# Three output biases moved from TensorE into x, ahead of time, on GpSimd: a two-layer transformer kernel with hand-ordered steps

## The chip, the cores and the metric

The kernel runs on one core of a Trainium2 chip. The metric is the device time of one execution in microseconds (us). TensorE does the matrix products and the transposes, VectorE (DVE) and ScalarE (ACT) the elementwise work, GpSimd (POOL) a few small operations, and SyncE (SP) issues every DMA.

## The reference

The input is x [64, 128, 256], a condition vector per sample [64, 256] and a context [64, 128, 256], all fp32. Two layers follow each other. `ln` is a layer norm without weights.

```python
# layer 0, per sample; six of nine vectors modulate, three are gates, all from the condition
m = silu(cond) @ w_ada + b_ada          # sh_msa sc_msa g_msa sh_mca sc_mca g_mca sh_mlp sc_mlp g_mlp
h = ln(x) * (1 + sc_msa) + sh_msa
x = x + (self_attention(h) @ w_so + b_so) * g_msa          # 16 heads of 16, 128 keys
h = ln(x) * (1 + sc_mca) + sh_mca
x = x + (cross_attention(h, ctx) @ w_co + b_co) * g_mca    # top 16 of 128 keys only
h = ln(x) * (1 + sc_mlp) + sh_mlp
x = x + (silu(h @ w_m1[a]) * (h @ w_m1[b]) @ w_m2 + b_m2) * g_mlp
# layer 1
nx = layer_norm(x); evidence = softmax(nx Wq (ctx Wk)^T / 16) ctx Wv
combined = [nx, evidence, cond]; probs = softmax(combined @ router_W + router_b)
routed = sum over 3 experts of probs * (silu(combined @ e_w1 + e_b1) @ e_w2 + e_b2)
gate = sigmoid(silu(combined @ gate_w1 + gate_b1) @ gate_w2 + gate_b2)
out = x + gate * (routed @ out_w + out_b)
```

## The kernel before

Samples are handled in 16 groups of four. A program of rounds pipelines them: in round r the engines work on stage A (self and cross attention) of group r and on stage B (the MLP of layer 0 and all of layer 1) of the group before. Round 0 has stage A and the setup products ("folds") alone, rounds 1 to 15 have both, and a last round has stage B alone. Within stage A one step k works on two samples at once: the self attention of sample k+1 and the cross attention of sample k-1 (`PARTS`); a round has four such k.

The order of the work is written out by hand in tables, one list of step names for each engine: `FIRST` for round 0, `PLAN` for rounds 1 to 15, `LAST` for the end. Each engine goes through its list in order; semaphores join them. The steps that matter here:

- `norm.k` (DVE, L1530): normalises the x tiles into `xn` for two samples; it needs `rstd`, which POOL makes in `stats.k` (L744).
- `soft.k`, `pick.k`, `turn.k`, `values.u`, `invert.u`, `output.u`: the softmax over scores on DVE and ACT (top 16 by two rounds of max and match_replace), its transposes on TensorE, the products with V, and the reciprocal of the row sums, which POOL copies wide (L750).
- `project.k` (PE, L968 to L977): the attention outputs times `w_so` and `w_co` into one PSUM bank, four products of 256 columns for two samples, and ahead of each pair a *row product*: a bf16 matmul of a 0/1 matrix `row_of[:, row, :]` with `bias_parts` (L973), which writes the bias row (split into three bf16 parts) to all 128 partitions.
- `residual.k` (DVE, L1496 and L1501): that PSUM times `gate_a` (the gates of two samples, repeated over the partitions by a DMA from the DRAM tensor `gates`), plus x.
- `mlp_down.i` (PE, L1046 and L1050): hidden times `w_m2`, for each of the four samples one row product (L1046) and eight products. `residual_b` (DVE, L1602 and L1605) multiplies by `gate_b` and adds x into `x2`.
- `mlp_b.k` (DVE, L1591 and L1595), `lnb`, `normb` (DVE and POOL), `query` (PE, L1059), the experts (PE, L1107) and `mix` (PE, L1122, with the row product L1125, which stays).
- POOL `add` (L759): 128x256 fp32, adds x2 to the output tile.
- Setup: ACT drains the gate products into `gate_rows` (L1186), DVE adds `b_gate` (L1718), and all engines pass a barrier (`s_ready`, reached by PE, ACT, DVE and POOL). SP then stores `gate_rows` to DRAM (L607), issues five weight loads, waits for the store, and goes on with `stats.-1`, which loads the first gate (L640).

Of the kernel before, what the change touches and what calls it, by code (L numbers as in the profile page):

```python
# [6 lines left out]
F32 = mybir.dt.float32  # L7
# [29 lines left out]
R_GATE, R_SO, R_CO, R_M2 = range(E, E + 4)  # L37
R_MINUS = E + 4
N_ROWS = E + 5
# [17 lines left out]
PARTS = {"project": (-1, -3), "residual": (-1, -3), "stats": (-1, 1), "norm": (-1, 1), "turn_x": (-1, 1),  # L57
# [29 lines left out]
def valid(step, n):  # L87
# [4 lines left out]
    if name in ("soft", "pick", "turn"):  # L92
# [7 lines left out]
    [(s, m) for m in range(MC) for s in ("mlp_a", "mlp_b")]  # L100
# [11 lines left out]
        q2k2.6 turn.53 mlp_a.0 q1k1.6 mlp_b.0 v.6 mlp_a.1 scores.14 mlp_b.1 mlp_a.2 mlp_b.2 mlp_a.3 turn.54  # L112
        mlp_b.3 mlp_a.4 mlp_b.4 mlp_a.5 turn.55 mlp_b.5 values.13 turn.56 mlp_a.6 mlp_b.6 project.7 turn.57
        mlp_a.7 scores.15 mlp_b.7 turn.58 mlp_down.0 mlp_down.1 turn.59 mlp_down.2 mlp_down.3 mlp_down.4
        mlp_down.5 mlp_down.6 mlp_down.7 turn_ctx.7 turn_x.7 values.14 q1k1.7 q2k2.7 turn.60 turn_b.4 turn.61
        query.0 query.1 scores.16 match.0 turn_ctx.8 turn.62 v.7 turn.63 weights.0 values.15 evidence.0
# [1635 lines left out]
```

## Time and profile before

| | |
|---|---|
| median of 3 runs | 3323.91 us (3318.4 to 3326.94) |
| profiled execution, its own time | 3321.87 us |
| its span in the trace | 3320.1 us |
| PE busy | 3209.7 us, 97% |
| DVE busy | 2508.5 us, 76% |
| ACT busy | 2035.3 us, 61% |
| POOL busy | 191.6 us, 6% |
| mean granted TensorE clock | 0.993 |

Busy time of PE is the union of its matmuls, the share is of the span. PEld is the weight load, which overlaps the matmuls. "Idle before" is time in which an engine had nothing running just ahead of an instruction, with the releaser that ended it. A releaser is inferred from semaphore events.

### The profile page before, as it was taken

How to read it: one execution, taken by the hardware profiler on the slowest of the kernel's cores; microseconds unless marked ns; L12 is line 12 of the kernel's file. 1: busy time of each engine (PE TensorE's matmuls, PEld its weight loads, DVE VectorE, ACT ScalarE, POOL GpSimd, SP SyncE). 2: the span in 40 equal slices, each digit the busy share in tenths (PEclk: the TensorE clock that was granted, in tenths of full speed). 3: DMA queues.
4: the chain of work that ended last, by engine and by line, in shares of the span. 5: the costliest groups of instructions: out<-in, count | busy, mean ns of one | idle time of the engine just before them, and what ended most of it. 6: DMA issues, size and time to landing. Idle time of an engine off the chain costs nothing.

```text
span 3320.1 us, 61528 instructions
## 1 busy us (share of the span) xinstructions
PE 3209.7 (97%) x19225; PEld 2143.9 (65%) x19225; DVE 2508.5 (76%) x11822; ACT 2035.3 (61%) x6693; POOL 191.6 (6%) x315
## 2 busy tenths in 40 slices
PE   7879999999999999999999999999999999999989
PEld 5756665667666576765667666566766656676555
DVE  2988777878778787877868777787877878877732
ACT  4866657566575756657566665756657575665523
POOL 1000000000000000000000000000000000000000
PEclk9999999999999999999999999999999999999999
DMA  7111010111100000000010100011010101100000
GB/s 220 30 36 31 12 28 20 28 31 28 31 10 27 23 28 31 26 22 13 28 31 28 31 12 25 23 28 31 28 31 1 32 27 28 31 15 15 23 5 7
DMA packets 102867, 96.34 MB, mean 29 GB/s; under 512 B 17378, under 2 KB 97102, under 8 KB 102030
## 3 DMA queue, kind: packets, MB, share of 16 engines
q1 hardware_dynamic: 102542, 92.40, 9.4%
q8 instruction: 156, 2.56, 0.3%
q14 instruction: 169, 1.38, 0.1%
HBM read 75.39 MB, written 16.97 MB: 28 GB/s over the span
## 4 chain that ended last, share of the span: by engine, by line
PE 87%; ACT 6%; DVE 3%; issue 3%; SPq 1%; POOL 0%; DMA 0%; POOLq 0%; ACTq 0%; DVEq 0%
PE bank L1107 22%; PE bank L1036 14%; PE bank L1122 11%; PE bank L958 9%; PE bank L1050 7%; PE bank L918 6%; PE score L905 4%; PE bank L975 3%; PE bank L935 3%; PE bank L1059 2%; PE bank L941 1%; ACT kM L1293 1%; PE bank L983 1%; ACT probT L1259 1%; PE bank L1069 1%
## 5 line engine op out<-in xcount | busy, mean ns | idle before, releaser
L1250 ACT ACTIVATE prob<-score,neg_max 128x128 f32<-128x128 f32 x2048 | 654.9, 384 | 180.4 <-DVE neg_max L1446 130.4
L1259 ACT ACTIVATE probT<-bank 128x512 f32<-128x512 f32 x512 | 311.5, 608 | 311.2 <-PE bank L918 308.8
L1036 PE MATMUL bank<-hB,w_m 128*128 128x512 f32 x1024 | 468.4, 597 | 0.4 <-ACT hB L1229 0.4
L1107 PE MATMUL bank<-hB,w_e 128*128 128x512 f32 x768 | 362.7, 595 | 0.0
L1107 PE MATMUL bank<-xnb,w_e 128*128 128x512 f32 x768 | 361.2, 593 | 0.0
L1122 PE MATMUL bank<-w_e,hidden 128*128 128x256 f32 x1536 | 354.0, 382 | 4.5 <-ACT hB L1229 4.3
L918 PEld LDWEIGHTS bank<-ident,prob 128*128 128x128 f32 x2048 | 243.7, 141 | 147.9 <-issue 125.1
L918 PE MATMUL bank<-ident,prob 128*128 128x128 f32 x2048 | 312.6, 275 | 15.2 <-ACT probT L1259 9.5
L1122 PEld LDWEIGHTS bank<-w_e,hidden 128*128 128x128 f32 x1536 | 284.5, 190 | 51.5 <-ACT hB L1229 7.9
L1036 PEld LDWEIGHTS bank<-hB,w_m 128*128 128x128 f32 x1024 | 183.5, 190 | 196.0 <-issue 152.7
L1463 DVE SCALAR_TENSOR_TENSOR prob<-left,prob 128x128 f32<-128x128 f32 x1024 | 246.4, 295 | 81.5 <-ACT prob L1250 75.1
L1344 ACT ACTIVATE z<-bank,vectors 128x128 f32<-128x128 f32 x896 | 258.3, 388 | 68.0 <-PE bank L1107 59.9
L1443 DVE MATCH_REPLACE8 left<-top,score 128x128 f32<-128x128 f32 x1024 | 274.7, 277 | 0.0
L1430 DVE TENSOR_REDUCE rowmax<-score 128x4 f32<-128x512 f32 x256 | 174.2, 680 | 130.7 <-PE score L905 130.6
L1453 DVE MATCH_REPLACE8 left<-top,left 128x128 f32<-128x128 f32 x1024 | 270.8, 276 | 0.0
L1570 DVE SCALAR_TENSOR_TENSOR hidden<-th,z 128x512 f32<-128x512 f32 x224 | 152.5, 686 | 140.9 <-ACT th L1349 140.9
L1050 PE MATMUL bank<-w_m,hidden 128*128 128x256 f32 x1024 | 229.8, 379 | 0.0
L1440 DVE MAX8 top<-score 128x8 f32<-128x128 f32 x1024 | 225.1, 280 | 1.5
L1250 ACT ACTIVATION_READ_ACCUMULATOR prob<-score,neg_max 128x1 f32 x1024 | 225.6, 220 | 0.0
L1450 DVE MAX8 top<-left 128x8 f32<-128x128 f32 x1024 | 221.6, 278 | 0.0
L1107 PEld LDWEIGHTS bank<-xnb,w_e 128*128 128x128 f32 x768 | 136.7, 190 | 127.2 <-issue 127.2
L1107 PEld LDWEIGHTS bank<-hB,w_e 128*128 128x128 f32 x768 | 136.6, 190 | 124.9 <-issue 124.0
(207 smaller groups left out, 5234.8 us busy)
## 6 DMA issues: line engine op xcount, KB each, us to landing
gate_a<-gates SPq DMA_DIRECT2D x128, 128.0 KB, 3.4
ctx_a<-in_ctx SPq DMA_DIRECT2D x64, 128.0 KB, 2.1
ctxT_kept<-ctxT SPq DMA_DIRECT2D x64, 128.0 KB, 2.2
gate_b<-gates SPq DMA_DIRECT2D x16, 512.0 KB, 4.5
ctx_b<-in_ctx SPq DMA_DIRECT2D x16, 512.0 KB, 5.9
ctxT_b<-ctxT_kept SPq DMA_DIRECT2D x16, 512.0 KB, 6.4
out<-z SPq DMA_DIRECT2D x64, 128.0 KB, 1.7
x_late<-in_x SPq DMA_DIRECT2D x40, 128.0 KB, 3.4
```

The source lines that it names most:

```text
L918: last = nc.tensor.transpose(ps[:, j * P:(j + 1) * P], prob[:, quarter_of(k), j, :], ident[:, :])
L958: last = mm(o, a, b, start=i == 0, stop=i == len(pairs) - 1)
L1036: last = mm(ps[:, :], w_m1[:, kk, c0:c0 + P], hB[:, kk, :], start=kk == 0, stop=kk == KC - 1)
L1050: last = mm(o, hidden[:, kk, at:at + P], w_m2[:, kk, :], start=False, stop=kk == MC - 1)
L1107: last = mm(bank[b][:, :], w[:, k0 + kk, c0:c0 + P], source[:, kk, :], start=k0 + kk == 0, stop=k0 + kk == 2 * KC - 1)
L1122: last = mm(o, hidden[:, j, k * P:(k + 1) * P], w, start=j == chunks[0], stop=e < E and j == chunks[-1])
L1250: last = f_(prob[:, q, j, :], score[:, q, j, :], ACT.Exp, scale=float(D) ** -0.5, bias=neg_max[:, q, j:j + 1], **kw)
L1259: f_(probT[:, quarter_of(k), :, :].rearrange("p j n -> p (j n)"), ps[:, :], ACT.Copy).then_inc(d, 1)
L1344: last = f_(z[:, k % 2, b * P:(b + 1) * P], ps[:, b * P:(b + 1) * P], ACT.Identity, bias=vectors[:, now[0] - 1, EB + k, b:b + 1])
L1443: n[j] = step(v.match_replace(left[:, j, :], top1[:, j, :], s[:, j, :], GONE))
L1453: n[j] = step(v.match_replace(left[:, j, :], top2[:, j, :], left[:, j, :], GONE))
L1463: last = v.scalar_tensor_tensor(prob[:, q, j, :], left[:, j, :], GONE, prob[:, q, j, :], ALU.is_equal, ALU.mult, accum_out=p_sum[:, u % 2, ...
```

## The change

The row products of `b_so`, `b_co` and `b_m2` go (8 in the four `project` steps and 4 in `mlp_down` of a round; the one of `gate_b2` stays). Instead the products gate times bias are made once for all samples in setup, by GpSimd: `gate_rows` has six rows for each sample, the three gates and the three gates times bias; GpSimd also takes over the addition of `b_gate` from DVE. All six go to DRAM. In stage A a new step `shift.k` follows `norm.k`: SP loads the two products into `shift_a` (one buffer; the load waits for the `shift` before), and GpSimd adds them to the x tiles, two adds of 128x256; `residual.k` waits for the `shift` that belongs to its samples, which is that of two steps before. In stage B a step `shift_b` adds the product of the MLP gate for four samples to x in one add of 128x1024, after `normb.3`; `gate_b` first holds the product and, once `shift_b` is through, is loaded again with the gate. All step tables are new.

```diff
-R_GATE, R_SO, R_CO, R_M2 = range(E, E + 4)
+R_GATE = E
...
 PLAN = {
     "dve": """
-        soft.55 mlp_b.0 v.6 soft.56 mlp_b.1 pick.55 mlp_b.2 mlp_b.3 invert.13 mlp_b.4 soft.57 soft.58 mlp_b.5
-        output.13 pick.58 soft.59 mlp_b.6 soft.60 soft.61 mlp_b.7 pick.59 residual.7 soft.62 stats.7 invert.14
-        pick.62 norm.7 residual_b.0 residual_b.1 lnb.4 output.14 normb.4 soft.63 pick.63 invert.15 match.0
+        soft.55 mlp_b.0 pick.55 mlp_b.1 mlp_b.2 v.6 soft.56 invert.13 mlp_b.3 soft.57 mlp_b.4 soft.58 output.13
+        pick.58 mlp_b.5 soft.59 mlp_b.6 soft.60 pick.59 mlp_b.7 residual.7 soft.61 residual_b.0 stats.7 soft.62
+        norm.7 invert.14 residual_b.1 lnb.4 output.14 normb.4 pick.62 soft.63 match.0 pick.63 invert.15
...
     "pool": """
-        invert.13 invert.14 stats.7 lnb.4 invert.15 stats.8 invert.16 invert.17 stats.9 invert.18 invert.19
-        add.0 add.1 stats.10 lnb.3 invert.20 add.2 add.3
+        invert.13 shift_b.0 stats.7 shift.7 invert.14 lnb.4 invert.15 invert.16 stats.8 shift.8 invert.17
+        invert.18 stats.9 shift.9 add.0 invert.19 add.1 stats.10 lnb.3 invert.20 add.2 shift.10 add.3
     """,
     "sp": """
-        turn_ctx.7 stats.7 turn_ctx.8 expert_end.0 add.0 turn_ctx.9 stats.8 add.1 turn_ctx.10 stats.9 add.2
-        stats.10 add.3
+        shift_b.0 shift.7 turn_ctx.7 turn_ctx.8 expert_end.0 stats.7 shift.8 stats.8 shift.9 add.0 add.1
+        shift.10 turn_ctx.9 add.2 add.3 stats.9 turn_ctx.10 stats.10
...
 FIRST = {
     "dve": """
-        stats.-1 norm.-1 soft.0 v.-1 soft.1 stats.0 invert.0 norm.0 soft.4 soft.5 output.0 v.0 invert.1 soft.8
+        stats.-1 norm.-1 stats.0 norm.0 soft.0 v.-1 soft.1 v.0 invert.0 soft.4 soft.5 invert.1 output.0 soft.8
...
     "pool": """
-        stats.-1 stats.0 invert.0 invert.1 stats.1 invert.2 invert.3 stats.2 invert.4 invert.5 stats.3 invert.6
+        stats.-1 shift.-1 stats.0 invert.0 invert.1 shift.0 stats.1 invert.2 shift.1 invert.3 stats.2 invert.4
...
     "sp": """
-        stats.-1 stats.0 turn_ctx.1 turn_ctx.2 stats.1 turn_ctx.3 stats.2 stats.3 turn_ctx.4 stats.4 stats.5
+        stats.-1 shift.-1 shift.0 shift.1 stats.0 turn_ctx.1 shift.2 turn_ctx.2 stats.1 turn_ctx.3 shift.3
...
+            def load_shift(i):
+
+                if i >= 0:
+                    sp.wait_ge(R["shifted"], i + 1)
+                for j, b in parts("shift", i, B):
+                    sp.dma_start(shift_a[:, j, :], gates_d[b:b + 1, N_GATES + 1 - j, :].to_broadcast([P, C]))\
+                        .then_inc(R["shift_loaded"], 16)
...
+                    elif name == "shift_b":
+                        sp.wait_ge(R["shifted_b"], r)
+                        load_gate_b(r - 1, 2)
...
+            pool.wait_ge(s_drain, SETUP.index(("gates", 1)) + 1)
+            pool.tensor_tensor(gate_rows[:, 0:N_GATES, :], gate_rows[:, 0:N_GATES, :], b_gate[:, :, :], ALU.add)\
+                .then_inc(s_gate, 1)
+            pool.wait_ge(s_gate, 1)
+            pool.tensor_tensor(gate_rows[:, N_GATES:, :], gate_rows[:, 0:N_GATES, :], b_out[:, :, :], ALU.mult)\
+                .then_inc(s_gate, 1)
...
+                    elif name == "shift":
+                        pool.wait_ge(R["xn_ready"], k + 2)
+                        pool.wait_ge(R["shift_loaded"], 16 * sum(len(parts("shift", i, B)) for i in range(-1, k + 1)))
+                        for j, b in parts(name, k, B):
+                            last = pool.tensor_tensor(x_tile(b), x_tile(b), shift_a[:, j, :], ALU.add)
+                        last.then_inc(R["shifted"], 1)
+                    elif name == "shift_b":
+                        x = x_of[(now[0] - 1) % 3]
+                        pool.wait_ge(R["xn_ready_b"], 2 * (now[0] - 1) + 1)
+                        pool.wait_ge(R["gate_b_loaded"], 32 * (now[0] - 1) + 16)
+                        pool.tensor_tensor(x[:, :, :], x[:, :, :], gate_b[:, :, :], ALU.add).then_inc(R["shifted_b"], 1)
...
-                        mm(o, row_of[:, (R_SO, R_CO)[j], :], bias_parts[:, :], start=True, stop=False)
...
-                    if half == 0:
-                        mm(o, row_of[:, R_M2, :], bias_parts[:, :], start=True, stop=False)
...
+                dve.wait_ge(R["shifted"], i)
...
-                    dve.wait_ge(R["gate_b_loaded"], 16 * now[0])
+                    dve.wait_ge(R["shifted_b"], now[0])
+                    dve.wait_ge(R["gate_b_loaded"], 32 * now[0])
...
-            done(v.tensor_tensor(gate_rows[:, :, :], gate_rows[:, :, :], b_gate[:, :, :], ALU.add))
```

## Rows read from the trace of the kernel before

**Rows 1.** Pieces of the chain that ended last: start, duration, what
```profile
236.34 7.06 PE bank L1036 x16
...
3004.22 7.06 PE bank L1036 x16
...
3170.34 27.57 PE bank L1036 x64
```

**Rows 2.** Busy time of each engine in stretches: a full round, the thinning round
```profile
core 0: us, PE busy (x) PEld busy (x) DVE busy (x) ACT busy (x) POOL busy (x), PEclk, DMA share, GB/s
236.34:434.01 197.67, 195.32 (x1186) 130.17 (x1185) 156.08 (x737) 125.51 (x415) 11.30 (x18) 1.00 0.09 25
3004.22:3170.17 165.95, 160.02 (x793) 101.70 (x793) 115.59 (x545) 78.22 (x233) 8.55 (x14) 0.99 0.06 16
```

**Rows 3.** What PE waited for in one full round (us, times, longest)
```profile
PE bank L1059 <- ACT hB L1235: 0.7, 1, 0.7
PE bank L1122 <- ACT hB L1229: 0.3, 1, 0.3
```

**Rows 4.** Busy time of each engine in a stretch of round 0
```profile
100.00:120.00 20.00, 16.36 (x150) 13.52 (x149) 19.44 (x124) 16.35 (x62) 0.40 (x1) 1.00 0.00 1
```

**Rows 5.** The row products among PE's groups of instructions
```profile
L973 PE MATMUL bank<-bias_parts,row_of 128*128 128x256 bf16 x128 | 35.2, 275 | 3.7 <-DVE qT L1482 3.5
L1046 PE MATMUL bank<-bias_parts,row_of 128*128 128x256 bf16 x64 | 17.4, 273 | 0.0
```

**Rows 6.** PE in order of time around one project and one mlp_down (start, duration)
```profile
1444.18 0.27 PE L973 MATMUL bank<-bias_parts,row_of 128*128 128x256 bf16 x1
1444.29 1.03 PE L975 MATMUL bank<-w_so,qT 128*128 128x256 f32 x4
1445.15 0.27 PE L973 MATMUL bank<-bias_parts,row_of 128*128 128x256 bf16 x1
...
1455.71 0.27 PE L1046 MATMUL bank<-bias_parts,row_of 128*128 128x256 bf16 x1
1455.82 3.62 PE L1050 MATMUL bank<-w_m,hidden 128*128 128x256 f32 x16
1459.28 0.27 PE L1046 MATMUL bank<-bias_parts,row_of 128*128 128x256 bf16 x1
```

**Rows 7.** GpSimd's 128x256 adds among its groups of instructions
```profile
L759 POOL TENSOR_TENSOR z<-z,x 128x256 f32<-128x256 f32 x64 | 46.4, 726 | 380.2 <-DVE z L1660 380.2
```

**Rows 8.** DMA issues on SP: median us to landing
```profile
gate_b<-gates SPq DMA_DIRECT2D x16, 512.0 KB, 4.5
```

**Rows 9.** DVE where residual_b begins, in the round from 1818.03 us on
```profile
1857.78 0.69 DVE L1602 TENSOR_TENSOR x<-bank,gate_b 128x512 f32<-128x512 f32 x1
```

**Rows 10.** One such add on POOL, and DVE at that moment
```profile
2007.99 0.72 POOL L759 TENSOR_TENSOR z<-z,x 128x256 f32<-128x256 f32 x1 [9.86 <-DVE z L1660]
```
```profile
2007.83 0.28 DVE L1463 SCALAR_TENSOR_TENSOR prob<-left,prob 128x128 f32<-128x128 f32 x1
...
2008.04 0.82 DVE L1463 SCALAR_TENSOR_TENSOR prob<-left,prob 128x128 f32<-128x128 f32 x1
```

**Rows 11.** What PE's weight loads waited for over the whole span
```profile
PEld bank L1036 <- DVE hidden L1595: 18.9, 37, 0.8
```

**Rows 12.** Setup and first steps in order of time: ACT, DVE, SP
```profile
29.96 0.38 ACT L1186 ACTIVATE gate_rows<-bank 64x256 f32<-64x256 f32 x1 [0.27 <-PE bank L825]
```
```profile
31.88 0.94 DVE L1718 TENSOR_TENSOR gate_rows<-gate_rows,b_gate 64x768 f32<-64x768 f32 x1
...
45.17 0.69 DVE L1430 TENSOR_REDUCE rowmax<-score 128x4 f32<-128x512 f32 x1 [8.74 <-PE score L905]
...
59.64 0.69 DVE L1430 TENSOR_REDUCE rowmax<-score 128x4 f32<-128x512 f32 x1 [0.42 <-PE score L905]
```
```profile
32.90 0.65 SPq L607 DMA_DIRECT2D gates<-gate_rows  x1
...
40.70 5.52 SPq L640 DMA_DIRECT2D gate_a<-gates  x2
```

More of the change, by code:

```diff
@@ L54 @@
 SELF, CROSS = 0, 1
-PARTS = {"project": (-1, -3), "residual": (-1, -3), "stats": (-1, 1), "norm": (-1, 1), "turn_x": (-1, 1),
+PARTS = {"project": (-1, -3), "residual": (-1, -3), "stats": (-1, 1), "norm": (-1, 1), "shift": (-1, 1), "turn_x": (-1, 1),
          "turn_ctx": (-1,), "q2k2": (-1,), "q1k1": (1,), "v": (-1, 1)}
@@ L99 @@
 STAGE_B = (
-    [(s, m) for m in range(MC) for s in ("mlp_a", "mlp_b")]
+    [("shift_b", 0)] + [(s, m) for m in range(MC) for s in ("mlp_a", "mlp_b")]
     + [("mlp_down", i) for i in range(MC)]
@@ L111 @@
     "pe": """
[L112 to L116, printed above, removed]
@@ new lines @@
+        turn.58 scores.15 mlp_a.7 mlp_b.7 mlp_down.0 mlp_down.1 mlp_down.2 mlp_down.3 mlp_down.4 mlp_down.5
+        turn.59 mlp_down.6 mlp_down.7 turn_ctx.7 turn_x.7 values.14 q1k1.7 q2k2.7 turn_b.4 turn.60 query.0
+        query.1 turn_ctx.8 turn.61 match.0 turn.62 v.7 turn.63 scores.16 weights.0 values.15 evidence.0
+        evidence.1 turn.64 router.0 project.8 router_turn.0 expert_x.0 expert_v.0 expert_x.1 turn.65 expert_v.1
+        scores.17 turn.66 expert_x.2 expert_v.2 expert_x.3 turn.67 expert_v.3 expert_x.4 turn_x.8 values.16
@@ L125 @@
+        scores.21 turn.82 mix0.2 mix1.2 turn.83 mix0.3 turn_ctx.10 turn_x.10 turn_b.3 values.20 turn.84 mix1.3
     """,
     "dve": """
[L127 to L130 removed]
@@ L136 @@
-        soft.83 pick.83 residual.10 mix1.1 soft.84 stats.10 lnb.3 mix0.2 normb.3 norm.10 mix1.2 invert.20 mix0.3
-        soft.85 output.20 turn_b.3 soft.86 mix1.3 pick.86
+        soft.55 mlp_b.0 pick.55 mlp_b.1 mlp_b.2 v.6 soft.56 invert.13 mlp_b.3 soft.57 mlp_b.4 soft.58 output.13
+        pick.58 mlp_b.5 soft.59 mlp_b.6 soft.60 pick.59 mlp_b.7 residual.7 soft.61 residual_b.0 stats.7 soft.62
+        norm.7 invert.14 residual_b.1 lnb.4 output.14 normb.4 pick.62 soft.63 match.0 pick.63 invert.15
@@ L138 @@
+        expert_end.0 mix0.0 soft.80 soft.81 soft.82 mix1.0 v.9 invert.19 pick.82 mix0.1 output.19 soft.83
+        residual.10 stats.10 mix1.1 pick.83 lnb.3 mix0.2 invert.20 normb.3 soft.84 norm.10 mix1.2 mix0.3
+        turn_b.3 soft.85 output.20 soft.86 mix1.3 pick.86
     """,
     "act": """
-        turn.53 q2k2.6 mlp_a.0 soft.55 q1k1.6 mlp_a.1 mlp_a.2 mlp_a.3 mlp_a.4 turn.54 soft.56 turn.55 mlp_a.5
-        soft.57 soft.58 output.13 turn.56 mlp_a.6 soft.59 mlp_a.7 turn.57 turn.58 soft.60 soft.61 turn.59
@@ L176 @@
+        turn_ctx.6 project.5 turn.42 scores.11 fold.27 turn.43 values.10 turn_x.5 fold.28 turn.44 q2k2.5 q1k1.5
+        fold.29 v.5 turn.45 scores.12 turn.46 turn.47 values.11 fold.30 turn.48 turn.49 project.6 turn.50
+        scores.13 turn.51 values.12 turn_x.6 turn_b.3 turn.52
     """,
     "dve": """
-        stats.-1 norm.-1 soft.0 v.-1 soft.1 stats.0 invert.0 norm.0 soft.4 soft.5 output.0 v.0 invert.1 soft.8
-        output.1 soft.9 residual.1 stats.1 soft.12 invert.2 norm.1 soft.13 output.2 v.1 invert.3 soft.16 soft.17
```

175 lines of the change are left out of this document (92 added, 83 removed).

## The prediction

> **What bounds the kernel now.** I read the totals first: PE is busy 97% of the span, DVE 76%, ACT 61%, POOL 6%. Such shares average over stages, so I next read the chain that ended last: its longest pieces return in each round with the same matmuls of the MLP, first at 236.34 and for the 15th time at 3004.22 us [rows 1]. That is 14 rounds in 2767.9 us, so 197.7 us a round. Then I asked for busy time in such stretches [rows 2]. In a full round PE is busy 195.3 of 197.7 us; DVE has 41.6 us and ACT 72 us to spare [rows 2]. The TensorE clock is granted in full (1.00, 2.4 GHz). A full round is bound by PE, and nearly all of its time is work: only 2.3 us are not, and what ends PE's idle time there are single waits of 0.3 to 0.7 us for ACT [rows 3]. So any matmul taken out of a round shortens it by its own pitch, provided the rest keeps the pace.
>
> Two stretches are different. In round 0 PE is busy only 16.4 of the 20 us from 100 to 120 us, while DVE is busy 19.4 [rows 4]; the stretches up to 220 us look alike, so DVE is the bound there, from about 80 us on. Before that, and from 3170 us on, where the stages of the last group are alone [rows 1], steps follow each other serially.
>
> **What leaves PE.** The row products are 192 in all, each recorded at about 274 ns [rows 5]. That is not what one costs: matmuls overlap, and the pitch counts. From the start of a row product to the start of what follows it is 0.11 us, both in project and in mlp_down, and from the start of one mlp_down row to the start of the next is 3.57 us, of which 3.46 belong to the 16 fp32 products (start to start) [rows 6]. So 0.11 us each, not 0.27. Their weight loads are hidden under the matmul before. Twelve a round give 12 x 0.11 = 1.32 us. Of the 192, ten lie in round 0, where DVE is the bound, and count nothing. The other 182 are in the 15 rounds with both stages and in the end: 182 x 0.11 = 20.0 us. Bounds: nothing, if the engines that feed PE held the pace by themselves; 182 x 0.27 = 49 us if a record's whole length counted, which the overlap in [rows 6] excludes. The fp32 weight loads that now follow directly on another matmul are a small risk, since they lost 0.11 us of cover; the 16 products after each row show that they keep a pitch of 0.216 us with no cover but each other.
>
> **What comes to POOL.** An add of 128x256 takes 726 ns there [rows 7]. Each shift has two, so four shifts are 5.8 us a round. shift_b has four times the elements; no row shows such a width, so its cost lies between 0.73 (if all were fixed) and 2.9 us (if all scaled), and I take 2.9, since an add of this engine is long for its width. Sum 8.7 us a round beside 11.3 busy now [rows 2]; POOL has 178 us to spare, so the work costs nothing as work. What can cost is what stands behind it. POOL's queue: behind shift.7 waits invert.14, the widening for values.14 on PE; it comes up to 1.5 us later, under mlp_down and turn_ctx. residual.k waits for the shift of two steps before, about 50 us earlier in the round, so this wait is met. shift_b runs behind invert.13, some 10 us into the round; then SP reloads gate_b, 4.5 us to landing [rows 8]. 10 + 0.4 + 2.9 + 4.5 is 18 us, and residual_b comes at 39.8 us [rows 9]. If this cover were gone, residual_b, and behind it lnb, the query and the experts, would be late by what is missing. SP's queue: it waits for shift_b first and then for no work of its own until turn_ctx.7; the context, x and output transfers behind the four shift loads are needed tens of us later. In the last round PE has 27.6 us of MLP products ahead of mlp_down [rows 1], more than the 8 us of shift_b and the reload.
>
> **DVE beside POOL.** This is the price in a full round. In [rows 10] POOL starts an add at 2007.99; DVE starts its next multiply-with-mask (left and prob, both in SBUF) at 2008.04, and that takes 0.82 us where the one before it took 0.28: it stood until POOL's add was over, 0.54 us lost. The Trainium skill, page "SBUF — State Buffer", section "Who interferes with whom", says it as a rule: a DVE instruction with two SBUF inputs contends with a GpSimd instruction that reads SBUF, for the whole instruction. The trace agrees with it. By its wording each start during the 2.9 us of shift_b could wait for nearly all of it; rival B prices that.
>
> Added are 8.7 us of such adds a round; at worst DVE loses all of it, at best nothing. Only some DVE instructions take two SBUF inputs (pick, the silu steps, the adds of x). After norm.k, where a shift starts, the table has mostly softmax maxima, which read PSUM or one input. After invert.13 comes mlp_b.3, whose first instruction (z and th) starts ahead of POOL, then soft.57, then mlp_b.4, which may wait about 1 us. So I estimate 2 us lost on DVE in a round, against 41.6 us to spare. But some of this lies where PE takes DVE's results with little reserve: weight loads of the MLP wait for the drained bank in 37 cases, 0.5 us each [rows 11], though PE's matmuls hide it. I put 0.2 us a round on PE: 15 x 0.2 = +3.0 us. Bounds: -1.0 a round (-15 us), if the new tables also close the waits of [rows 3]; +1.3 (+20 us), if half the estimated loss and some of the tables' slack reach PE.
>
> **Setup and round 0.** GpSimd now adds b_gate and multiplies, each 64x768, after ACT's drain ends at 30.34. Nothing shows these on POOL. From above three times 726 ns each, 4.4 us together; from below the 0.94 us of DVE's add each [rows 12], 1.9. I take the upper, same engine and kind: ready at 34.7, where now DVE ends at 32.8. The barrier is late by 1.9 us (0 from below). Next late is what waits for a store to land. Now SP stores at 32.90 and passes the wait at 40.70; the first gate load and the next take 5.52 us to issue, because the DMA queues are full of weights [rows 12]. The new POOL list has shift.-1 ahead of stats.0, and the new DVE list has norm.0 (which needs stats.0) ahead of soft.0. So the first softmax waits for: store at 34.8, wait passed at 42.6, gate load, shift load issued near 47.7, landed 3 us later at 50.8, then 0.73 for the add and about 1 us for rstd and norm: 52.5 us. Now it starts at 45.17: 7.3 us late. Part comes back, because norm.0, turn_x.0 and v.0 are then done, and the third softmax (now at 59.64, after other waits) needs them. I take +4, with 0 and +9 as ends. DVE is the bound for the rest of round 0, so losses against the adds of shift.1 to shift.6 count there in full: two waits of 0.5, +1.0 (0 to 4).
>
> **Sum:** -20.0 + 3.0 + 4.0 + 1.0 = -12.0 us. The profiled execution took 3321.9, which becomes 3309.9; on the median of 3323.9, 2 us above it, 3311.9. I predict 3312. A measurement of this kernel tells 0.3%, 10 us, from no change.
>
> **Rivals.**
> A (the forecast). Each round falls to 196.6 us, the start costs 5 us. 3312, own range 3303 to 3318. Chance 0.47.
> B. DVE's waits for GpSimd reach PE. Place: shift_b beside the MLP steps, and the two adds of each shift beside pick and silu. Price: each us a round on PE costs 15 us. At 1.0 instead of 0.2 it gives 3312 + 12 = 3324, no change; from 2.0 a round on it is slower by over 10 us (3339), the other side. For it: [rows 10] and the small reserve in [rows 11]. Against: 41.6 us of reserve on DVE [rows 2]. Same 0.10, slower 0.12.
> C. The start pays its full price. The store, the wait and the full queue put round 0 at its upper ends, 9 + 4 instead of 5: 3312 + 8 = 3320, within 0.3%. For it: DVE is busy 19.4 of 20 us later on, so a late start is not made up [rows 4]. Chance 0.18.
> D. The new tables close PE's waits as well. PE's idle time falls by half, 1 us a round, and the start is repaid by a better order: 3312 - 18 + 5 = 3299. For it: all lists were made anew, with PE's load lower. Against: the waits left are of 0.3 to 0.7 us each [rows 3]. Chance 0.13.
> That the row products don't shorten PE's rounds at all (another engine paces them) would give 3324 + 8 = 3332; [rows 2] leave it hardly anything, and it shares the slower case of B.
>
> Faster by over 0.3% (below 3314) are D and most of A: 0.55. Same: the rest of A with B's mild form and C, 0.33. Slower 0.12. The range runs from D's value to B's beginning: 3299 to 3328.
>
> **What the profile after would show.** L973 and L1046 gone, and rounds of 196.5 us between the same matmuls, against 197.7; PE busy 194.0 in a round. POOL busy near 20 us in a round, with an add of about 2.9 us; if it is much shorter, B is weaker still. DVE's multiply-with-mask or silu steps at up to 0.8 us and more beside POOL's adds. First softmax maximum near 52 us. I would be wrong first if the rounds shrink by less than 1 us (B), or if the first MLP matmul of round 1 comes over 8 us later than 236.3 (C).

## The result and the profile after

The changed kernel takes 3285.6 us (median of 4 runs, 3285.5 to 3289.0), the kernel before 3321.7 us beside it: ratio 0.9896, 95% interval 0.9883 to 0.9908. It is 36 us faster, where 12 us were forecast, and the time lies below the range of 3299 to 3328. The profiled execution has a span of 3283.6 us.

The page of the kernel after, totals: busy us, share of the span, instructions.
```profile
span 3283.6 us, 61598 instructions
PE 3169.5 (97%) x19033; PEld 2142.4 (65%) x19033; DVE 2548.9 (78%) x11821; ACT 2037.8 (62%) x6693; POOL 337.4 (10%) x462
```
There are 192 matmuls less, the row products, and 147 GpSimd instructions more. The chain of the kernel after has the same MLP products in each round (the answer to [rows 1]; the same products, in one group of 24 where two of 16 stood):
```profile
238.35 10.50 PE bank L1076 x24
...
2972.07 10.50 PE bank L1076 x24
```
2733.7 us for 14 rounds is 195.27 us a round; before it was 197.70. So 2.43 us a round, times 15, are all of the 36 us, and the prediction had 1.1. The busy time of each engine in one round, and in the stretch of round 0 that [rows 4] show (columns as in [rows 2]):
```profile
433.56:628.80 195.24, 192.64 (x1174) 130.13 (x1173) 158.55 (x737) 125.57 (x415) 20.40 (x27) 1.00 0.11 33
100.00:120.00 20.00, 17.48 (x194) 15.36 (x194) 19.29 (x108) 18.07 (x74) 1.58 (x3) 1.00 0.01 3
```
PE's busy time fell by 2.68 us in a round [rows 2], twice what twelve row products cost by their pitch; its idle time is 2.60 instead of 2.35. So PE is still what bounds a round, and waits have been added, not removed, while something besides the row products has left its busy time. DVE is busy 2.5 us longer for the same 737 instructions. [rows 3] show two of the five entries in the list of what PE waited for in that round; the other three are:
```profile
PE bank L935 <- ACT probT L1259: 0.4, 1, 0.4
PE bank L918 <- ACT probT L1259: 0.3, 1, 0.3
PE bank L918 <- ACT kM L1293: 0.2, 1, 0.2
```
L918 is the transposes of the probabilities (L919 under the new tables), L935 the products with V. The five add up to 1.9 us. In one round of the kernel after PE waited for (us in all, times, longest):
```profile
PE bank L1097 <- ACT hB L1273: 0.8, 1, 0.8
PE bank L1076 <- DVE z L1700: 0.4, 1, 0.4
PE bank L982 <- POOL p_inv_wide L791: 0.3, 1, 0.3
PE bank L999 <- DVE qT L1520: 0.3, 1, 0.3
PE bank L992 <- DVE z L1700: 0.3, 1, 0.3
PE bank L992 <- DVE z L1687: 0.2, 1, 0.2
```
L1076 is the MLP product (L1036 before), L982 the copy of 1/sum through TensorE, L999 the projections, L992 a transpose, L1097 the query. These add up to 2.3 us.

GpSimd's groups in the kernel after (count | busy us, mean ns of one | idle before, what ended it), the answer to [rows 7]:
```profile
L791 POOL COPY p_inv_wide<-p_inv 128x256 f32<-128x256 f32 x132 | 67.0, 508 | 1487.3 <-DVE p_inv L1513 1487.3
L780 POOL TENSOR_TENSOR x_late<-x_late,shift_a 128x256 f32<-128x256 f32 x80 | 58.9, 752 | 61.3 <-DVE xn L1569 61.3
L786 POOL TENSOR_TENSOR x_late<-x_late,gate_b 128x1024 f32<-128x1024 f32 x10 | 28.0, 2800 | 0.0
```
The start, in order of time: GpSimd, then SP, then DVE. These rows answer to [rows 12].
```profile
30.21 1.82 POOL L756 TENSOR_TENSOR gate_rows<-gate_rows,b_gate 64x768 f32<-64x768 f32 x1 [23.53 <-ACT gate_rows L1224]
32.11 1.80 POOL L759 TENSOR_TENSOR gate_rows<-gate_rows,b_out 64x768 f32<-64x768 f32 x1
...
50.30 0.72 POOL L780 TENSOR_TENSOR x_in<-x_in,shift_a 128x256 f32<-128x256 f32 x1 [12.89 <-DMA shift_a<-gates]
50.98 0.56 POOL L774 TENSOR_TENSOR deviation<-deviation,minus_half 128x1 f32<-128x1 f32 x1
```
```profile
34.33 0.47 SPq L612 DMA_DIRECT2D gates<-gate_rows  x1
...
41.09 6.08 SPq L645 DMA_DIRECT2D gate_a<-gates  x1
47.20 4.17 SPq L653 DMA_DIRECT2D shift_a<-gates  x2
```
```profile
51.57 0.41 DVE L1569 TENSOR_SCALAR xn<-x_in,mean_var,deviation 128x256 f32<-128x256 f32 x1 [12.98 <-POOL deviation L774]
51.90 0.68 DVE L1468 TENSOR_REDUCE rowmax<-score 128x4 f32<-128x512 f32 x1
```
The chain is the one that was forecast: store, gate load, shift load, GpSimd's add at 50.30, rstd at 50.98, norm.0 at 51.57, first softmax maximum at 51.90 (forecast 52.5, before 45.17). PE stands still meanwhile:
```profile
52.04 0.69 PE L1023 MATMUL bank<-ident,xn 128*128 128x128 f32 x2 [5.26 <-DVE xn L1569]
```
The mean granted TensorE clock is 0.60 from 48 to 52 us and 0.55 from 52 to 56, where it is 1.00 in the kernel before; over 40 to 80 us it is 0.85 against 0.98. The two levels are 1.2 and 2.4 GHz, so PE was at the lower one for longer.

### The profile page after: what moved, and what is told of

Same layout as the page of the kernel before. It is cut to its first block, busy times and chain, and to the rows that moved or that the text cites. A ratio compares the mean times of both kernels' runs of the same rounds, so it can differ in the third digit from the quotient of the medians.

```text
span 3283.6 us, 61598 instructions
## 1 busy us (share of the span) xinstructions
PE 3169.5 (97%) x19033; PEld 2142.4 (65%) x19033; DVE 2548.9 (78%) x11821; ACT 2037.8 (62%) x6693; POOL 337.4 (10%) x462
## 4 chain that ended last, share of the span: by engine, by line
PE 77%; DVE 19%; issue 2%; ACT 2%; SPq 1%; DMA 0%; POOL 0%; DVEq 0%; POOLq 0%; ACTq 0%
PE bank L1145 23%; PE bank L1076 13%; PE bank L999 8%; PE bank L1088 7%; PE bank L959 5%; PE bank L1160 5%; PE score L946 3%; PE bank L1015 2%; PE bank L976 2%; PE bank L1097 2%; DVE prob L1501 2%; DVE left L1481 2%; DVE left L1491 1%; DVE top L1434 1%; DVE top L1478 1%
## 5 line engine op out<-in xcount | busy, mean ns | idle before, releaser
L1076 PE MATMUL bank<-hB,w_m 128*128 128x512 f32 x1024 | 464.1, 597 | 7.0 <-DVE z L1700 6.1
L1076 PEld LDWEIGHTS bank<-hB,w_m 128*128 128x128 f32 x1024 | 185.7, 190 | 217.8 <-issue 154.0
L1501 DVE SCALAR_TENSOR_TENSOR prob<-left,prob 128x128 f32<-128x128 f32 x1024 | 253.4, 302 | 89.6 <-ACT prob L1288 88.4
L791 POOL COPY p_inv_wide<-p_inv 128x256 f32<-128x256 f32 x132 | 67.0, 508 | 1487.3 <-DVE p_inv L1513 1487.3
L1088 PEld LDWEIGHTS bank<-w_m,hidden 128*128 128x128 f32 x1024 | 193.3, 190 | 32.6 <-ACT th L1354 7.5
```

The costliest lines, as they stand in the source:

```text
L1076: last = mm(ps[:, :], w_m1[:, kk, c0:c0 + P], hB[:, kk, :], start=kk == 0, stop=kk == KC - 1)
L1088: last = mm(o, hidden[:, kk, at:at + P], w_m2[:, kk, :], start=kk == 0, stop=kk == MC - 1)
L1501: last = v.scalar_tensor_tensor(prob[:, q, j, :], left[:, j, :], GONE, prob[:, q, j, :], ALU.is_equal, ALU.mult, accum_out=p_sum[:, u % 2, ...
```

## The experiments

The change has three parts that can be parted: the row products go (P), GpSimd's setup, loads and shifts come (G), and the tables are new (T). Medians in us; before ran at 3319 to 3323 beside each; the differences are taken from 3321.7 unless another is named. "Round" is the distance between the same MLP products; "first" is the first mlp_down of the trace. "First" is the weaker measure: executions of the kernel before, all the same program, took 3315.9 to 3328.2 us, at a mean granted clock of 0.995 in the fastest and 0.990 in the slowest, and the lower clock lies mostly in round 0 and at the end; in the full rounds shown here it is 1.00.

| kernel | what it has | median | ratio, 95% | round | first |
|---|---|---|---|---|---|
| before | | 3321.7 | | 197.70 | 265.8 |
| after | P, G, T | 3285.6 | 0.9883 to 0.9908 | 195.27 | 266.8 |
| e1 | P | 3312.5 | 0.9966 to 0.9984 | 197.25 | 270.5 |
| e2 | T | 3277.7 | 0.9851 to 0.9885 | 195.23 | 259.5 |
| e3 | P, T | 3261.7 | 0.9806 to 0.9835 | 194.21 | 258.1 |
| e4 | P, G | 3345.3 | 1.0049 to 1.0081 | 199.1 | 264.5 |
| e5 | after, stats.0 first | 3279.1 | 0.9864 to 0.9894 | 195.24 | 259.6 |
| e6 | after, all adds thin | 3271.8 | 0.9842 to 0.9871 | 194.27 | 267.6 |
| e7 | after, shift_b alone | 3277.3 | 0.9853 to 0.9886 | 194.83 | 261.9 |
| e8 | after, shift.k alone | 3290.0 | 0.9896 to 0.9926 | 195.47 | 267.2 |
| e9 | e7, narrower setup | 3274.4 | 0.9843 to 0.9870 | 194.78 | 259.1 |
| e10 | T in FIRST only | 3315.5 | 0.9976 to 0.9994 | 197.70 | 260.2 |
| e11 | T in PLAN only | 3280.2 | 0.9866 to 0.9901 | 195.21 | 261.7 |
| e12 | e5, shift.7 later | 3287.2 | 0.9882 to 0.9909 | 195.64 | 261.4 |
| e13 | e2, four scores moved | 3313.9 | 0.9959 to 0.9983 | 197.85 | |
| e14 | after, shift.10 thin | 3277.7 | 0.9842 to 0.9875 | 194.52 | |
| e15 | after, shift.7 to 9 thin | 3282.0 | 0.9861 to 0.9890 | 194.94 | |
| e16 | after, shift_b thin | 3286.2 | 0.9876 to 0.9905 | 195.22 | |

### The parts: e1 to e4

**e1_old_norow**: before, without the two calls (three biases are missing from the output).
```diff
-                        mm(o, row_of[:, (R_SO, R_CO)[j], :], bias_parts[:, :], start=True, stop=False)
-                        mm(o, row_of[:, R_M2, :], bias_parts[:, :], start=True, stop=False)
```


> The kernel before, its old tables untouched, with the twelve row products of b_so, b_co and b_m2 left out (these three biases are missing from the output, nothing takes their place). Theory T (the new tables gave what exceeds 20 us): a row product is worth its pitch of 0.11 us, so 182 of them give 20 us: ratio 0.994, a round of 196.35 us instead of 197.7. Rival W (a row product costs more than its pitch, by a switch between bf16 and fp32 or by its weight load): the whole 36 us come here, ratio 0.989, a round near 195.2 us. Rival K (other engines pace the round with the old tables): ratio above 0.998.

**e2_new_rows**: before, with the new lists, the words shift and shift_b taken out of them.
```diff
-PLAN = { the old lists }   FIRST = { the old lists }
+PLAN = { the new lists without shift.k, shift_b.0 }   FIRST = { likewise }
```


> The kernel before with the step tables of the changed kernel, the shift steps taken out of them; the row products stay on TensorE, so nothing else of the change is in it. Theory T: the tables alone are worth 16 to 20 us: ratio 0.995, a round near 196.5 us. Rival W: the tables alone are worth nothing, ratio 0.998 to 1.002. A start that is not held up by the shift load should bring its first softmax maximum to about 46 us.

**e3_new_norow**: both edits.

> New tables without shift steps and without the twelve row products (three biases missing from the output): the changed kernel without its GpSimd part. All theories: it shows what the adds, waits, loads and the later start cost, as the difference to the changed kernel at 3285.6 us. By my prediction these cost 8 us (5 at the start and in round 0, 0.2 us a round), so 3277.5; if DVE's waits for GpSimd (2.5 us more DVE busy time a round) never reach TensorE and the start is made up, 3285.

**e4_old_shift**: the changed kernel with the old order on PE, DVE and ACT; the shift steps stand in the old lists of POOL and SP, mostly where the new ones have them. Two places differ: shift.7 stands behind invert.14, and in round 0 shift.-1 stands behind stats.0 and invert.0, so the start is not late (first mlp_down 264.5).
```diff
-        invert.13 invert.14 stats.7 lnb.4 invert.15 stats.8 invert.16 invert.17 stats.9 ...
+        invert.13 shift_b.0 invert.14 stats.7 shift.7 lnb.4 invert.15 stats.8 invert.16 shift.8 invert.17 stats.9 shift.9 ...
```


> The whole change with the old order of TensorE, DVE and ScalarE; only the shift steps are placed into the old lists of GpSimd and SyncE. Theory T: 20 us gained by the row products less what the GpSimd part costs, 3302 to 3310, and a round near 196.4 us. Rival W: 3285 to 3293. If the old order leaves DVE no room for its waits beside GpSimd, slower than e1 by over 5 us.

The four times give the terms: T alone -44 us (before to e2); P -16 us under the new tables (e2 to e3) and -9 under the old (before to e1; -8 against the 3320.8 beside it); G +24 under the new (e3 to after) and +33 under the old (e1 to e4), 28 of it in the rounds. -44 - 16 + 24 is the 36 us of the result. The idea of the change, without a new search of the tables, makes the kernel slower by 24 us (e4); the tables alone, without the idea, are 8 us faster than the changed kernel. None of the four expectations had the size: e1 fell between theory T and rival K, e2 gave more than twice the 16 to 20 us, e3 was 16 us below the lower value, and e4 was slower by 35 us or more than theory T had it; only its last clause came true. The late first mlp_down of e1 (270.5) is no effect of the edit that can be named: its trace is of one of its slowest executions (3317.2 us, where the others reach down to 3309.5), with a granted clock of 0.79 and 0.50 in the two stretches from 48 to 56 us, and its first softmax maximum is at 45.69. One round in each of e1, e2 and e3:
```profile
438.36:635.57 197.21, 194.41 (x1174) 129.71 (x1173) 156.05 (x737) 125.44 (x415) 11.30 (x18) 1.00 0.09 25
```
```profile
425.91:621.14 195.23, 193.54 (x1185) 130.60 (x1185) 156.89 (x737) 125.57 (x415) 11.41 (x18) 1.00 0.08 25
```
```profile
423.77:617.99 194.22, 192.52 (x1174) 130.15 (x1173) 156.91 (x737) 125.59 (x415) 11.42 (x18) 1.00 0.08 25
```
Read e2 against [rows 2]. It is the same work, 1185 matmuls, yet PE's busy time is 1.78 us shorter, and its idle time 1.69 instead of 2.35. Its waits are 1.3 us (0.8 for ACT at the query, 0.3 and 0.2 for z) instead of 1.9; the 0.7 us for probT are gone. So part of what a trace calls busy is no work. Here is one such place: PE, then its weight loads, in the kernel before, and the same step in e2.
```profile
1922.74 0.60 PE L918 MATMUL bank<-ident,prob 128*128 128x128 f32 x4
1923.27 1.15 PE L905 MATMUL score<-kM,qT 32*128 32x256 f32 x16
1924.35 1.13 PE L958 MATMUL bank<-w_kv,ctxT 128*128 128x256 f32 x4
1925.31 1.03 PE L958 MATMUL bank<-w_qkv,hT 128*128 128x256 f32 x4
```
```profile
1924.35 0.73 PEld L958 LDWEIGHTS bank<-w_kv,ctxT 128*128 128x128 f32 x4 [0.33 <-issue]
```
```profile
1898.94 0.60 PE L919 MATMUL bank<-ident,prob 128*128 128x128 f32 x4
1899.37 1.03 PE L959 MATMUL bank<-w_kv,ctxT 128*128 128x256 f32 x4
1900.24 1.03 PE L959 MATMUL bank<-w_qkv,hT 128*128 128x256 f32 x4
```
```profile
1899.27 0.73 PEld L959 LDWEIGHTS bank<-w_kv,ctxT 128*128 128x128 f32 x4
```
The four products of w_kv take 0.96 us from start to start behind the score products and 0.87 behind transposes: behind the scores, whose tiles have 32 rows, the first weight load does not run ahead of its matmul. The record of the group is longer by that tenth, so it counts as busy. Comparing the pitch of every matmul of one round by its neighbour, no one pair of neighbours makes more than 0.6 us of the difference between before and e2, and some pairs go the other way. About half of the 2.4 us lies at places where PE also stands idle (0.66 us idle time, and as much again in the records beside it), the other half in small lengthenings without idle time. [rows 3] could not show these.

### Which lists: e10, e11, e13

**e10_first_only** and **e11_plan_only**: before with the new lists of round 0 alone, and of the full rounds alone.

> The kernel before with the new lists of round 0 alone (shift steps taken out), PLAN as before. If the tables' 43 us are the sum of a start that is 6 us earlier and rounds that are 2.5 us shorter, this gives 6 to 8 us (ratio 0.998) and rounds of 197.7 us.

> The kernel before with the new PLAN lists alone (shift steps taken out), round 0 as before. Expected 34 to 37 us (ratio 0.989), rounds of 195.2 us, first mlp_down near 266. If the two parts only work together (the hand-over from round 0 to the first full round), less than 30 us.

e10 gives 5 us, by a round 1 that begins 5.6 us earlier, with rounds of 197.70 as before; e11 gives 40 us. So the gain is mostly that of the full round's order: 15 rounds, shorter by 2.49, are 37 of the 40 us. The rest is more than was expected (34 to 37), and the first mlp_down comes at 261.7, where about 266 was expected though round 0 is as before; the granted clock from 160 to 220 us is 0.94 there and 0.88 in the kernel before.

**e13_scores_swap**: e2, with four steps of TensorE's list changed with a neighbour.
```diff
-v.8 scores.18 turn.71 ... scores.19 turn.74 expert_v.10 ... scores.20 turn.78 mix1.0 ... scores.21 turn.82 mix0.2
+scores.18 v.8 turn.71 ... turn.74 scores.19 expert_v.10 ... turn.78 scores.20 mix1.0 ... turn.82 scores.21 mix0.2
```


> The kernel of before with the new step tables (e2), and in TensorE's list of a full round four steps changed places with a neighbour: scores.18 now goes ahead of v.8, and scores.19, scores.20 and scores.21 go behind the transposes that stood behind them, so that in four places a round a step of full-size matmuls follows directly on the scores, as it did in the old list. Gap theory (a full-size group that follows the 32-row score matmuls loses about 0.1 us in which nothing is loaded): 4 x 0.1 = 0.4 us a round, round 195.6 us, 3277.7 + 6 = 3284. Rival (the small gaps that the new tables took away are data that come a tenth late in the old order, and the place of the scores alone does not matter): within 0.1 us a round, 3278 plus or minus 2. Rival 2 (the scores' own time matters more, since soft and pick start from them): a change of over 0.5 us a round in either direction.

The four exchanges cost 36 us, 2.6 us a round: as much as the whole new order had brought, and six times what the gaps behind the scores would make. That is the second rival. They do not bring back the old order, as the expectation had it: scores.18 and scores.21 then stand beside the neighbours that they have in the old list, but the old list has scores.20 ahead of turn.78, as the new one has. One round of e13, and what PE waited for in it:
```profile
428.60:626.45 197.85, 194.51 (x1185) 130.84 (x1185) 157.06 (x737) 125.76 (x415) 11.41 (x18) 1.00 0.08 25
```
```profile
PE bank L919 <- ACT probT L1260: 1.6, 2, 0.8
PE bank L1060 <- ACT hB L1236: 0.8, 1, 0.8
PE bank L919 <- ACT prob L1251: 0.5, 1, 0.5
```
1.65 us of the 2.62 are idle time; the two entries with L919 make 2.1 us, and the 0.5 us for z are gone. They are transposes that wait until ACT has made the probabilities or has emptied the bank. The other 0.97 us are in busy. Around scores.21 the rows are these, e2 first:
```profile
589.98 1.15 PE L906 MATMUL score<-kM,qT 32*128 32x256 f32 x16
591.05 0.66 PE L919 MATMUL bank<-ident,prob 128*128 128x128 f32 x4
591.55 5.35 PE L1123 MATMUL bank<-w_e,hidden 128*128 128x256 f32 x24
596.73 1.03 PE L1123 MATMUL bank<-w_g,hidden 128*128 128x256 f32 x4
```
```profile
595.48 0.63 PE L919 MATMUL bank<-ident,prob 128*128 128x128 f32 x4 [0.78 <-ACT probT L1260]
596.04 1.15 PE L906 MATMUL score<-kM,qT 32*128 32x256 f32 x16
597.12 5.45 PE L1123 MATMUL bank<-w_e,hidden 128*128 128x256 f32 x24
602.40 1.03 PE L1123 MATMUL bank<-w_g,hidden 128*128 128x256 f32 x4
```
In e2 the transposes run behind the scores and do not wait. In e13 they stand ahead of them, come before ACT is ready, and hold up the scores too, from which the next softmax starts. The tenth behind the scores is there as well (5.28 us from start to start instead of 5.18), but it is the small part. So the order is sharp: a step put one place off, 0.5 to 1 us of work, costs two thirds of a us a round on the average of the four, which were not parted. That this is how the old order lost its 2.4 us is not shown. It has the same kind of wait, for probT, but only 0.7 us of it; what makes up the rest of its loss stays open.

### The start: e5

**e5_start_swap**
```diff
-        stats.-1 shift.-1 stats.0 invert.0 invert.1 shift.0
+        stats.-1 stats.0 shift.-1 invert.0 invert.1 shift.0
```


> The changed kernel with one swap in GpSimd's list of round 0: stats.0 ahead of shift.-1, so that the first softmax no longer waits for the first shift load. Theory N (norm.0 behind the load is what makes the start late: e3 without shifts reaches the first mlp_down at 258.1 us, the changed kernel at 266.8): first softmax maximum at 46 to 47 us instead of 51.9, and the whole kernel 4 to 8 us faster, 3278 to 3282. Rival (the later barrier, DVE's waits beside GpSimd's adds and SyncE's queue in round 0 make up the 8.7 us): under 2 us faster.

With rstd for norm.0 ahead of the shift, the first softmax maximum comes at 46.58 us instead of 51.90, and the first mlp_down at 259.6 instead of 266.8. The kernel takes 3279.1 instead of 3285.6, and the rounds stay at 195.24. So the start's price is for the most part this one place in GpSimd's list: 6.5 us of it can be had back for nothing. The clock has a share in it that no run parts: with the swap PE no longer stands still for 5.26 us, and the granted clock from 48 to 56 us is 1.00 instead of 0.60 and 0.55.

### What a round pays for GpSimd: e6 to e8, e12, e14 to e16

**e6_thin_adds**: waits, loads and instructions stay, the adds are one column wide.
```diff
-last = pool.tensor_tensor(x_tile(b), x_tile(b), shift_a[:, j, :], ALU.add)
+last = pool.tensor_tensor(x_tile(b)[:, 0:1], x_tile(b)[:, 0:1], shift_a[:, j, 0:1], ALU.add)
-pool.tensor_tensor(x[:, :, :], x[:, :, :], gate_b[:, :, :], ALU.add)
+pool.tensor_tensor(x[:, 0, 0:1], x[:, 0, 0:1], gate_b[:, 0, 0:1], ALU.add)
```


> The changed kernel with all waits, loads and steps in place, but each shift add one column wide instead of 256 or 1024 (the three biases reach only the first column, so the output lacks them elsewhere). Theory P (the 1.06 us a round that the GpSimd part costs come from the time of the adds: DVE standing beside them, 2.5 us a round, and GpSimd's later widening copies): a round of 194.2 to 194.4 us as in e3 instead of 195.27, total 3268 to 3272 with the late start kept. Rival Q (the waits and the places of SyncE and GpSimd steps cost it): round stays at 195.0 to 195.3, total over 3281.

The round falls to 194.27, which is e3's 194.21: the loads, SP's queue and the added waits cost 0.05 us a round, and the adds' own time costs the rest, 1.00. DVE is busy 25.6 us less in all than in the kernel after (2523.3 against 2548.9).

**e7_only_shift_b**: mlp_down's bias through GpSimd, the row products of project stay. **e8_only_shift_a**: the other way round.
```diff
 e7: +                        mm(o, row_of[:, (R_SO, R_CO)[j], :], bias_parts[:, :], start=True, stop=False)   (project; no shift.k)
 e8: +                        mm(o, row_of[:, R_M2, :], bias_parts[:, :], start=True, stop=False)   (mlp_down; no shift_b)
```


> New tables; only the MLP bias goes through GpSimd (shift_b, one add of 2.8 us a round), the 8 row products of project stay on TensorE. Against e2 (3277.7, round 195.23): four row products out are worth 0.34 us a round at the 0.085 us each that e2 and e3 show. If the long add carries the price of the GpSimd part, a round is 195.2 to 195.9; if the four shifts of stage A carry it, 194.9 and a total near 3273, and the start is not late beyond 2 us.

> New tables; only the attention biases go through GpSimd (four shifts a round), the 4 row products of mlp_down stay on TensorE (they add the gate bias row there in place of b_m2, so the output is off by that). Against e2: eight row products out, 0.68 us a round, 194.55 if the four shifts cost nothing in a round; 195.2 to 195.6 if they carry the price. The start is as late as in the changed kernel, 8 us.

Against e2, e7 has four row products less and a round of 194.83, 0.40 shorter: they give their full pitch, and the 2.8 us add costs nothing. e8 has eight less and is 0.24 longer; 8 x 0.085 is 0.7, so its shifts cost 0.9 us a round. The totals are less clear than the rounds: e7 took 3277.3 where 3273 was expected, with its first mlp_down 2.4 us behind e2's. Parting them so says that the price is that of the four short steps, not of the long add.

**e12_swaps**: e5, and in the full round
```diff
-stats.7 shift.7 invert.14 lnb.4 invert.15
+stats.7 invert.14 lnb.4 shift.7 invert.15
```


> e5 (changed kernel, stats.0 ahead of shift.-1) and in each round shift.7 moved in GpSimd's list from ahead of invert.14 and lnb.4 to behind both. In the changed kernel TensorE waits 0.3 us a round for the widened reciprocals that stand behind shift.7. If GpSimd's queue order is a part of the 1.06 us a round, the round falls from 195.24 to 194.9 or less and the total from 3279 to near 3274; if only DVE's waits beside the adds count, the adds meet other DVE steps and the round stays within 0.2.

PE's wait for p_inv_wide is gone from the waits, and one of 0.5 us for xnb of DVE (L1445, the normalised x of stage B) stands in its place. The round is 0.40 longer than e5's, the kernel 8 us slower. This was a miss.

**e14_thin_shift10**, **e15_thin_shift789**, **e16_thin_shiftb**: e6's edit for one kind of step at a time.
```diff
+w = slice(0, 1 if k >= 7 and k % 4 == 2 else C)      (e14; e15: k % 4 != 2; e16: shift_b alone)
```


> The changed kernel, with the two GpSimd adds of one of a full round's four stage-A shift steps (shift.10 and the one of each later round in its place, beside the last mix of stage B) made one column wide instead of 256, so three of four biases are added. All waits and loads stay. e6, with all adds thin, gives back 13.8 us of the 24 us that GpSimd's part costs. Theory Z (the price of a round lies where this shift stretches VectorE's two additions of the mixed bias to z, 0.49 to 0.82 us each, and the wait of TensorE's first MLP product for z, 0.4 us): 0.7 us a round back, round 194.55, 3285.6 - 10 = 3275.5. Rival S (it lies in the other three shifts, where the copy of p_inv for TensorE queues behind an add): below 0.2 us a round, 3283 to 3286. Rival E (each shift the same share): 0.25 us a round, 3282.

> The changed kernel, with the GpSimd adds of the other three stage-A shift steps of a full round (shift.7, 8 and 9 and their like) one column wide; shift.10 and shift_b stay whole. All waits and loads stay. Theory Z: 0.3 us a round back (the copy of p_inv behind shift.7, 0.3 us of TensorE's wait), round 194.9, 3281. Rival S: 0.8 to 1.0 us a round back, round 194.3, 3272. Rival E: 0.75 us a round, 3274.

> The changed kernel, with the GpSimd add of shift_b (128x1024, 2.8 us) one column wide; the four stage-A shifts stay whole. All waits and loads stay. It stretches one VectorE instruction of a softmax (the negated maximum, 128x4, from 0.17 to 0.74 us), but e7, which has this add and no stage-A shift, paid nothing for it. Theory (nothing of the price is its own, but shift.7 stands right behind it on GpSimd and starts 2.8 us later for it, so the copy of p_inv comes late): 0.3 us a round back, round 194.95, 3281. Rival (it costs nothing in company either): 3285 to 3286. Rival (the late softmax costs as much as its stretch): 0.57 us a round, 3277.

By the round: shift.10 0.75 us, the other three together 0.33, shift_b 0.05; the sum of 1.13 is e6's 1.00 within 0.2. In e15 two of PE's waits are gone, those for p_inv_wide and qT of 0.3 us each. Theory Z holds, in both runs that bear on it; e16's own expectation of 0.3 was a miss. The totals are noisier: e14's four executions took 3273.9 to 3280.0, where its rounds alone would give 3274.3, and e16's profiled one took 3290.5, the other three 3285.7 to 3286.6. In these two profiles round 1 begins later (240.12 and 243.08 us instead of 238.35); in e16 the granted clock is 0.96 from 80 to 160 us, where it is 1.00 in the kernel after.

The place itself, in the kernel after: GpSimd's adds of shift.10, then DVE beside them, and the same two instructions of DVE in e6.
```profile
610.32 1.60 POOL L780 TENSOR_TENSOR x_in<-x_in,shift_a 128x256 f32<-128x256 f32 x2
```
```profile
610.50 0.83 DVE L1690 SCALAR_TENSOR_TENSOR z<-bias_mix,route,z 128x256 f32<-128x256 f32 x1
611.37 0.83 DVE L1691 SCALAR_TENSOR_TENSOR z<-bias_mix,route,z 128x256 f32<-128x256 f32 x1
```
```profile
609.93 0.48 DVE L1690 SCALAR_TENSOR_TENSOR z<-bias_mix,route,z 128x256 f32<-128x256 f32 x1
610.45 0.48 DVE L1691 SCALAR_TENSOR_TENSOR z<-bias_mix,route,z 128x256 f32<-128x256 f32 x1
```
Each waits for one of the two adds, 0.35 us, and z is what PE's next MLP products wait for: "L1076 <- DVE z L1700" of 0.4 us is in the waits of after, e8, e15 and e16, and not in those of e3, e6, e7 and e14. Of e14's 0.75 us this wait accounts for 0.4; the rest has no named wait.

Beside shift_b another kind of DVE instruction is held up:
```profile
442.26 2.80 POOL L786 TENSOR_TENSOR x_late<-x_late,gate_b 128x1024 f32<-128x1024 f32 x1
```
```profile
444.35 0.75 DVE L1469 TENSOR_SCALAR neg_max<-rowmax 128x4 f32<-128x4 f32 x1
```
This one has a single tensor input, 128x4, and takes 0.17 us elsewhere; here it lasts until 445.10, when the add of GpSimd is just over (445.06). The Trainium skill, page "SBUF — State Buffer", section "Who interferes with whom", counts tensor_scalar among the operations that can enter a two-port mode of DVE, if their operands allow it, and then shut GpSimd out, or are shut out. The trace agrees, with 0.17 against 0.75 us; that the instruction was in that mode no row shows.

### The better version: e9

**e9_shift_b_narrow**: e7, whose GpSimd setup is 256 columns wide instead of 768; DVE adds b_gate to the other two gates, and four rows instead of six go to DRAM.
```diff
-pool.tensor_tensor(gate_rows[:, 0:N_GATES, :], gate_rows[:, 0:N_GATES, :], b_gate[:, :, :], ALU.add)
+pool.tensor_tensor(gate_rows[:, 2, :], gate_rows[:, 2, :], b_gate[:, 2, :], ALU.add)
```


> e7 (new tables, only the MLP bias through GpSimd) with a narrower setup: GpSimd adds and multiplies only the one gate it needs (256 instead of 768 wide), DVE adds b_gate to the other two again, only four rows go to DRAM. If e7's later start against e2 (first mlp_down 261.9 against 259.5) is the price of the two 1.8 us operations ahead of the barrier, the first mlp_down comes near 260 and the total is 3274 to 3276, below e2 and the changed kernel. If it comes from SyncE's lists, no change: 3277.

3274.4 us, 11 us below the changed kernel and 47 below the one before: the long add that costs nothing, four row products less, and the start at its old place (first mlp_down 259.1). Its interval overlaps with those of e2 and e7, so that it is better than these is not shown.

## Why the prediction was wrong

**The failed step is the price of the tables.** The text had "nearly all of its time is work" from 195.3 of 197.7 us busy, priced the new order at nothing, and gave rival D at most 1 us a round, half of PE's idle time. Of the waits it read two of five, 1.0 of 1.9 us. The new order alone brought 2.4 us a round, 1.8 of them out of busy time (e2). Busy time was taken for work. Which places of the old order lost it is known only in part (e13). With -44 in place of 0 the same sum is far below the range. The other errors have the opposite sign, which is why the total missed by only 26 us; that is luck.

**Row products.** The pitch of 0.11 us from [rows 6] was the right reading against 0.27, but it is a ceiling. Under the new tables twelve gave 1.02 us a round (0.085 each); under the old tables they gave 0.45 a round. So -16 instead of -20, and -9 in the old order. A likely reason is that in a list of fixed order an earlier PE meets the data of other engines earlier: e1's idle time is 2.80 us in a round, before's 2.35.

**DVE beside POOL.** The mechanism was right, and [rows 10] showed it. DVE became 2.5 us longer in a round, but 0.8 of this comes with the tables alone (156.91 in e3 against 156.08); GpSimd's part is 1.6, where about 2 had been estimated. Only the share that reaches PE was mis-sized: 1.06 us a round instead of 0.2, close to rival B's mild form, which had 0.10. The place was wrong as well: rival B had the long shift_b beside the MLP steps first, and it costs nothing (e7, e16); the two short adds beside the last additions to z cost 0.76 (e14). Another 0.33 belong to the other three shifts (e15). The prediction looked for DVE instructions with two inputs, and did not ask which of them PE waits for next.

**POOL's own times.** shift_b at 2.9 us (2.80 measured), four shifts at 5.8 (two times 752 ns each, 6.0), 20 us busy in a round (20.4): right. The setup's two operations take 3.6 us together, between the bounds of 1.9 and 4.4, of which the upper was taken; the store comes at 34.33 instead of 34.8. residual_b and SP's queue: no wait for them appears in the round, as forecast, and e6 puts both at 0.05 us. That invert.14 behind shift.7 would stay hidden was wrong: PE waits 0.3 us for p_inv_wide.

**The start.** The first softmax at 51.90 us, by the chain that was written out (52.5), was right to 0.6 us. How much of it is given back was not: e3 to after is 8.7 us at the first mlp_down, where 4 + 1 was taken. The end of that range, 13, was rival C. e5 shows what it hangs on. The sum had no term for the clock, which was 0.85 from 40 to 80 us instead of 0.98. Nor is DVE the bound in all of round 0 after 80 us, as the text had it: in the kernel before, PE is busy 18.8 of the 20 us from 120 to 140 and DVE 18.0.

**In sum**, of the 12 us forecast -20 became -16, +3 became +16, +4 and +1 became +9, and 0 became -44: -35 us, where 36 were measured.

## What to carry to other kernels

Where a change brings a new order along, run the new order without the change and the change without the new order; here they are -44 and +24 us. A busy share of 99% on TensorE does not say that its order is free: compare the pitch of one group behind different neighbours, add up all of its waits and not the longest two, and do not price a removed matmul above its pitch, nor at its pitch where the lists are left as they were. Of adds put on GpSimd, ask which VectorE instructions start beside them, one-input tensor_scalar included, and whether TensorE's next operand is among them; a long add beside a softmax was free, two short ones ahead of a matmul's input were not.

## What the hardware showed

- A group of 128-row products directly behind 32-row score products took 0.96 us (before) instead of 0.87 (e2), and its first weight load started only with the matmul, recorded as busy.
- Exchanging four steps of TensorE's list with their neighbours cost 2.6 us of a 195 us round (e13).
- GpSimd's add took 2.80 us for 128x1024 and 0.73 to 0.75 for 128x256, so nearly by the element; its 128x256 copy rose from a mean of 417 ns (before) to 458 with the new tables alone (e2, e3) and 508 with the adds (after). So GpSimd is held up too: in the kernel after one such copy (at 688.94) took 0.40 us with no DVE instruction of two SBUF inputs beside it, and one (at 709.25) 0.74 us beside one that ran until 709.73.
- Behind a standstill of TensorE from 46.8 to 52.0 us the granted clock was 0.55 from 52 to 56 us (after); without it, in e5 and before, it was 1.00. It is not the only thing that lowers it there: e1 has no such standstill and 0.50.
- SP's issue of one gate load at the start took 6.08 us (after).
